# Cross-attention and a mixture of experts: splitting most expert weights inside the expert bodies, experts ordered by early counts

## The edit

The staging buffer goes. One area holds nine regions of half-split size; eight of them receive the raw float32 weights of the eight experts (bodies 4 to 11 of attention), and an expert's halves are written over a region that is free by then. The order of the experts is found on the chip: the counts of the first 10 pairs (not 12) sort them, fullest first, and the early table now covers 32 tiles (not 16), at least four for each place in the order by the code's own bookkeeping. Eight quarters of weights are split in the bodies 26 to 34 of attention, the other 24 in the expert bodies 2 to 25, and TensorE waits for an expert's four quarters before its first product. The tables hold regions in place of expert numbers. The hidden values' buffers move from the staging buffer into freed rows of x. VectorE, no longer POOL, copies the tokens' numbers into the rows. More bodies stand unrolled: the attention loop covers bodies 12 to 19 (before 12 to 27), the expert loop 28 to 67 (before 12 to 67).

```diff
-    EARLY, NE = 12, 16
+    EARLY, NE = 10, 32
+    FIRST = NE // E
...
-        w_hi = sb("w_hi", [P, E * 4, WPART], f16)
-        w_lo = sb("w_lo", [P, E * 4, WPART], f16)
+        wt = sb("wt", [P, (E + 1) * 2 * WE], f16)
+        w_raw = wt[:, :].bitcast(f32)
...
-        A_LOOP = (12, NT - 4)
+        A_LOOP = (12, 20)
-        F_LOOP = (12, (NF - 3) // 4 * 4)
+        F_LOOP = (28, (NF - 3) // 4 * 4)
+        SPLIT_A, SPLIT_F = SORT + 2, 2
+        def split_in(a, f):
+            n = a - SPLIT_A if a is not None else f - SPLIT_F + 8
+            if a is not None and n >= 4:
+                n = n - 1 if n > 4 else 32
+            return divmod(n, 4) if (0 <= n < 8 if a is not None else 8 <= n < 4 * E) else None
...   SP
+                if isinstance(i, int) and 4 <= i < 4 + E:
+                    load_weights(i - 4)
...   POOL
-                    nc.gpsimd.tensor_copy(notes(rows[:, wp, :, :].bitcast(i32), 1),
-                                          token[:, bass.ds(w * 2, 2)].unsqueeze(2).to_broadcast([P, 2, E]))
...   ACT, attention body
-                if part(0):
-                    ex = part(0)[0]
-                    for m in {0: (0,), 1: (0, 1), 2: (1, 2), 3: (2,)}[q]:
-                        act.wait_ge(w_loaded[m], ex * 16 + 16)
-                    nc.scalar.activation(one(w_hi, ex * 4 + q), stage[:, q * WPART:(q + 1) * WPART], ACT.Copy, scale=SW).then_inc(s["w_hi_ready"], 1)
+                if isinstance(i, int) and split_in(i, None):
+                    high_weights(*split_in(i, None))
...   ACT, expert body (between high(i) and the copy of yo(i - 2))
+                if isinstance(i, int) and split_in(None, i):
+                    high_weights(*split_in(None, i))
...   DVE
-                if q % 2 == 1 and part(-1):
-                    lower_weights(*part(-1))
+                if q % 2 == 1 and isinstance(i, int) and split_in(i - 1, None):
+                    low_weights(*split_in(i - 1, None))
...
+                    v.tensor_copy(notes(rows[:, wp, :, :].bitcast(i32), 1), token[:, bass.ds(w * 2, 2)].unsqueeze(2).to_broadcast([P, 2, E]))
...
+                if isinstance(i, int) and SORT <= i < SORT + 2:
+                    sort_steps(i - SORT)
...   DVE, new: 18 small operations in the bodies 24 and 25, most of them a chain
+            def sort_steps(n):
+                if n == 0:
+                    dve.wait_ge(s["base_ready"], EARLY)
+                    dve.wait_ge(s["x_freed"], 1)
+                    link2(v.tensor_tensor(full_i[:, :], base[0:1, EARLY % 2, :], region[0:1, :], ALU.subtract))
+                    link2(v.tensor_scalar(full[:, :], full_i[:, :], P.bit_length() - 1, None, ALU.logical_shift_right))
+                    link2(v.scalar_tensor_tensor(fullest[:, :], full[:, :], float(E), iota_e[0:1, :], ALU.mult, ALU.subtract))
+                    link2(v.tensor_tensor(more[:, :, :], all_places(fullest), fullest.unsqueeze(2).to_broadcast([1, E, E]), ALU.is_gt))
+                    link2(v.tensor_reduce(place[:, :], more[:, :, :], AX.X, ALU.add))
+                else:
...
...   DVE, expert body (after low_half(i) and the steps of the late table)
+                if isinstance(i, int) and split_in(None, i):
+                    low_weights(*split_in(None, i))
...   PE, up product of tile t
+                if isinstance(t, int):
+                    pe.wait_ge(s["w_lo_ready"], 4 * (min(t // FIRST, E - 1) + 1))
```

More of the change, by code:

```diff
@@ L138, in xattn_moe, with weights, unsplit @@
         done = sb("done", [1, E])
-        w_hi = sb("w_hi", [P, E * 4, WPART], f16)
-        w_lo = sb("w_lo", [P, E * 4, WPART], f16)
         WE = 4 * WPART
-        def weights(tile, ex, first, n):
-            flat = tile[:, :, :].rearrange("p a n -> p (a n)")
-            return flat[:, bass.ds(ex * WE + first, n)]
+        wt = sb("wt", [P, (E + 1) * 2 * WE], f16)
+        w_raw = wt[:, :].bitcast(f32)
+        tab_src = sb("tab_src", [1, E], i32)
+        tab_dst = sb("tab_dst", [1, E], i32)
+        def weights(half, region_n, first, n):
+            return wt[:, bass.ds(region_n * (2 * WE) + (half * WE + first), n)]
+        def unsplit(region_n, first, n):
+            return w_raw[:, bass.ds(region_n * WE + first, n)]
         taken = {"hi": 0, "lo": 0}
         def early(where, shape, half=False):
-            area = {"hi": w_hi, "lo": w_lo}[where][:, :, :].rearrange("p a n -> p (a n)")
+            area = wt[:, {"hi": 0, "lo": E * WE}[where]:{"hi": E * WE, "lo": 2 * E * WE}[where]]
             size = 1
@@ L191, in xattn_moe, with table @@
         vT_hi, vT_lo = (vT_all.bitcast(f16)[:, n * NP * NB * PADDED:(n + 1) * NP * NB * PADDED].rearrange("p (a b c) -> p a b c", a=NP, b=NB) for n in range(2))
[L193 to L196, removed]
         yo = x[:, 0:4, :]
+        FREED = 19
+        xf = x[:, :, :].rearrange("p t d -> p (t d)")
+        silu = xf[:, 4 * D:4 * D + F]
+        hid = xf[:, 6 * D:6 * D + 2 * F].rearrange("p (s f) -> p s f", s=2)
+        halves = xf[:, 10 * D:10 * D + 2 * F].bitcast(f16).rearrange("p (s n) -> p s n", s=2)
+        tables = [14 * D]
+        def table(*shape):
+            n = shape[0] * (shape[1] if len(shape) > 1 else 1)
+            tables[0] += n
+            assert tables[0] <= FREED * D
+            flat = xf[0:1, tables[0] - n:tables[0]]
+            return flat.rearrange("p (n m) -> p n m", n=shape[0]) if len(shape) > 1 else flat
+        more, is_at, by_place, by_place_2, by_place_3, upto_1 = (table(E, E) for n in range(6))
+        fullest, place, es, fs, rs, offn, hr, ts = (table(E) for n in range(8))
+        past_1, of_place_1 = (table(NE, E) for n in range(2))
+        eid_1, rowj_1, differs_1, note_1, hr_1 = (table(NE) for n in range(5))
         gT = a_hi[:, 0:2, :, :].rearrange("p b k n -> p (b k n)")[:, 0:8 * D].rearrange("p (s c n) -> p s c n", s=4, n=P)
@@ L213, in xattn_moe @@
         eid, rowj, spare = (prob[0:1, 1, n * NL:(n + 1) * NL] for n in range(3))
-        differs = prob[0:1, 1, 3 * NL + E * E:4 * NL + E * E]
+        differs, notej, hrj, spare_note = (prob[0:1, 1, 3 * NL + E * E + n * NL:3 * NL + E * E + (n + 1) * NL] for n in range(4))
+        of_place = pT[0:1, 0, 0:NL * E].rearrange("p (j e) -> p j e", e=E)
         ps = stack.enter_context(nc.psum_tensor("ps", [P, 8, 512], f32))
@@ L233, in xattn_moe @@
         hlo_ready down_ready yo_ready xn2_hi rows_filled issued_sp rows_complete
-        early_chain early_table early_rows""".split()
+        early_chain early_table early_rows sorted x_freed region_table""".split()
         s = {n: sem(n) for n in names}
@@ L288, in pair @@
                     return (w, w % 2) if (i - o) % 2 == 0 and 0 <= w < NW else None
-                def part(c):
-                    return divmod(i + c, 4) if 0 <= i + c < 4 * E else None
-                body(i, i % 4, lambda c: 0 <= i + c < NT, pair, part)
+                body(i, i % 4, lambda c: 0 <= i + c < NT, pair)
             for i in range(A_FIRST, A_LOOP[0]):
@@ L300, in pair @@
                         return (ii * 2 + h, h % 2) if (q - o) % 2 == 0 else None
-                    def part(c, q=q):
-                        return ii + (q + c) // 4, (q + c) % 4
-                    body(ii * 4 + q, q, lambda c: True, pair, part)
+                    body(ii * 4 + q, q, lambda c: True, pair)
             for i in range(A_LOOP[1], A_LAST + 1):
@@ L397, in _, with load_weights @@
                      w2_in.rearrange("e (k p) f -> e p k f", p=P)]
-            w_dst = [stage[:, m * KD * F:(m + 1) * KD * F].rearrange("p (k f) -> p k f", k=k) for m, k in enumerate((KD, KD, KF))]
-            for m in range(3):
-                sp.dma_start(w_dst[m], w_src[m][0]).then_inc(w_loaded[m], 16)
+            def load_weights(ex):
+                for m, k in enumerate((KD, KD, KF)):
+                    sp.dma_start(unsplit(ex, m * KD * F, KD * F).rearrange("p (k f) -> p k f", k=k), w_src[m][ex]).then_inc(w_loaded[m], 16)
             sp.wait_ge(s["consts_ready"], 3)
@@ L405, in _, with body @@
             sp.dma_start(out[T:T + P, :], pad[:, 0:D]).then_inc(s["spare_filled"], 16)
-            def body(i, q, live, pair, part):
+            def body(i, q, live, pair):
                 if live(-3):
@@ L410, in body @@
                     sp.wait_ge(s["x1_ready"], t + 1)
+                    if isinstance(i, int) and t == FREED:
+                        sp.wait_ge(s["x1_stored"], 16 * FREED)
+                        sp.sem_inc(s["x_freed"], 1)
                     sp.dma_start(out[bass.ds(t * P, P), :], one(x, t)).then_inc(s["x1_stored"], 16)
[L413 to L417, removed]
             def load(t, sl, r):
@@ L434, in first_loads, with attend_body @@
                     load(t, t, first[t])
-            def attend_body(i, q, live, pair, part):
-                body(i, q, live, pair, part)
+            def attend_body(i, q, live, pair):
+                body(i, q, live, pair)
                 if isinstance(i, int) and i == 0:
@@ L443, in attend_body @@
```

(115 more changed lines are left out.)

52 lines of the change are left out of this document (15 added, 37 removed).

## The computation

```python
x = x + xattn(layernorm(x), ctx_768)       # q = x@Wq, k,v = ctx@Wk,Wv; softmax(q k / 8) v @ Wo + bo
h = layernorm(x)
logits = h @ gate_kernel                   # 8 experts
w, idx = top_k(logits, 2); w = softmax(w)
y_e = (silu(h @ w0[e]) * (h @ w1[e])) @ wo[e]      # 256 -> 512 -> 256, for each expert
x = x + sum over the two chosen e of w_e * y_e
```

## Baseline

| | us |
|---|---|
| median of 3 runs (lowest to highest) | 525.87 (521.67 to 530.8) |
| profiled execution, own time | 522.97 |
| profiled execution, span | 521.0 |
| TensorE busy | 481.3 (92%) |
| VectorE busy | 295.3 (57%) |
| ScalarE busy | 303.8 (58%) |
| POOL busy | 263.3 (51%) |

### Its profile

The page is one execution under the profiler, slowest core; times in us unless marked ns, Lnnn a source line. Parts: engine busy times, 40 slices in busy tenths (PEclk is TensorE's granted clock), DMA queues, the critical chain, the costliest instruction groups (busy, mean ns, idle before and its releaser), DMA issues.

```text
span 521.0 us, 12737 instructions
## 1 busy us (share of the span) xinstructions
PE 481.3 (92%) x2940; PEld 315.6 (61%) x2941; DVE 295.3 (57%) x988; ACT 303.8 (58%) x949; POOL 263.3 (51%) x280
## 2 busy tenths in 40 slices
PE   8879899999999998689899999999999999999991
PEld 4547777777777776455455565565565556555551
DVE  1865799999999999875443333333333333333330
ACT  3555999999998997654334343434434444443440
POOL 9000227888888887766433433343343334344343
PEclk9968999999999999999999999999999999999995
DMA  8940034445543554368997978888888988888873
GB/s 246 313 132 1 0 126 152 135 155 157 185 143 114 172 184 129 91 153 158 211 150 117 141 122 139 133 138 128 126 133 141 138 133 134 126 133 142 129 105 50
DMA packets 159950, 71.86 MB, mean 138 GB/s; under 512 B 128892, under 2 KB 153137, under 8 KB 159921
## 3 DMA queue, kind: packets, MB, share of 16 engines
q1 hardware_dynamic: 135697, 52.66, 44.9%
q0 software_dynamic: 13424, 18.23, 20.4%
q10 hardware_dynamic: 10800, 0.63, 1.6%
HBM read 18.93 MB, written 24.64 MB: 84 GB/s over the span
## 4 chain that ended last, share of the span: by engine, by line
PE 44%; POOL 15%; issue 12%; DMA 8%; SPq 7%; DVE 7%; ACT 6%; POOLq 1%; ACTq 0%; DVEq 0%
PE ps L1126 13%; PE ps L1127 13%; PE ps L1128 13%; POOL expert_rows L519 8%; DMA a_hi<-stage 3%; POOL prob L549 3%; DMA out<-x,note 3%; SPq L469 2%; ACT prob L672 2%; SPq L423 2%; POOL r L527 2%; SPq L329 2%; DVE a_lo L787 1%; PE ps L1174 1%; PE ps L1173 1%
## 5 line engine op out<-in xcount | busy, mean ns | idle before, releaser
L1126 PE MATMUL ps<-w_hi,a_hi 128*128 x568 | 185.5, 327 | 11.0 <-DMA a_hi<-stage 8.2
L576 POOL DMA_INDIRECT out<-x,note x71 | 110.4, 1555 | 163.4 <-DMA out<-x,note 81.6
L1128 PE MATMUL ps<-w_hi,a_hi 128*128 x568 | 185.5, 327 | 0.0
L1127 PE MATMUL ps<-w_lo,a_hi 128*128 x568 | 185.4, 326 | 0.0
L987 DVE SCALAR_TENSOR_TENSOR stage<-ps,stage 128x512 f32<-128x512 f32 x71 | 49.1, 692 | 123.8 <-PE ps L1128 113.0
L716 ACT ACTIVATE stage<-stage 128x512 f16<-128x512 f32 x71 | 44.7, 630 | 97.4 <-DVE stage L987 95.5
L1126 PEld LDWEIGHTS ps<-w_hi,a_hi 128*128 128x128 f16 x568 | 55.6, 98 | 53.8 <-issue 19.0
L1215 PE MATMUL ps<-b_all,pT 128*128 128x264 f32 (+1 forms) x320 | 78.5, 392 | 8.2 <-DVE logit L938 6.5
L672 ACT ACTIVATE prob<-ps,bias 128x77 f32<-128x77 f32 x256 | 79.3, 346 | 10.5 <-DVE bias L965 10.4
L519 POOL DMA_INDIRECT expert_rows<-rows,row_at x64 | 70.9, 1108 | 17.5 <-issue 15.0
L991 DVE TENSOR_TENSOR stage<-stage 128x512 f16<-128x512 f32 x71 | 49.1, 692 | 50.9 <-ACT stage L716 50.9
(11 more groups left out here) (205 smaller groups left out, 605.1 us busy)
## 6 DMA issues: line engine op xcount, KB each, us to landing
stage<-in_L_ffn_w_kernel SPq DMA_DIRECT2D x16, 512.0 KB, 4.3
x<-in_x SPq DMA_DIRECT2D x4, 1024.0 KB, 11.3
stage<-in_L_ffn_wo_kernel SPq DMA_DIRECT2D x8, 512.0 KB
out<-x SPq DMA_DIRECT2D x32, 128.0 KB
expert_rows<-pad SPq DMA_DIRECT2D x11, 136.0 KB, 5.8
a_hi<-expert_rows SPq DMA_TRANSPOSE x71, 3.6
a_hi<-stage SPq DMA_TRANSPOSE x71, 3.4
note<-expert_rows ACTq DMA_DIRECT2D x71, 1.0 KB
```

Of the source, the lines that this page charges most:

```text
L576: nc.gpsimd.indirect_dma_start(out[:, :], bass.IndirectOffsetOnAxis(ap=note_u[:, sl, 1:2], axis=0), yo[:, sl, :], None, compute_op=ALU.add ...
L1126: mm(dst, hi, w_hi_, start=first, stop=False)
L1127: mm(dst, hi, w_lo_, start=False, stop=False)
L1128: return mm(dst, lo, w_hi_, start=False, stop=final)
```

## A guess before measuring

It took TensorE's 5.0 us a tile (POOL 4.9) to bound mid-attention. Gains of 8 and 2 us, less 1.5 us for the sort and 1 us for the tail, net 7.5 us: 518.4 us, range 510 to 526.

## Timing with the edit

Change in run time: +1.7%.

| | before | after |
|---|---|---|
| median (lowest to highest), us | 522.58 (520.21 to 530.8), 20 runs | 532.41 (528.08 to 543.09), 20 runs |
| ratio, 95% interval | | 1.0166 [1.0139, 1.0194] |
| profiled span, us | 521.0 | 536.3 |
| TensorE / VectorE / ScalarE / POOL busy, us | 481.3 / 295.3 / 303.8 / 263.3 | 485.2 / 302.6 / 304.0 / 259.2 |

The change made the kernel slower by 1.7%. The ratio compares the fast executions alone (so the loss is 1.66% of 522.58 us, 8.7 us, where the medians differ by 9.8 us), and the execution of after that was profiled took 538.0 us and isn't one of them, so the losses read from its trace are larger than the usual ones.

The account below looks back on a forecast made before the run.

Parts of the forecast that it names:

- I expect nothing lost there: Expert stage: 3.9 us bodies have room for 0.87 and 0.95 us more of split work, so loss nothing.
- The way to a slower kernel that the prediction named: Expert bodies: splits delay hidden values or output copy, TensorE waits; 22.8 us more, 541 us; slower by over 2%: 0.07.
- A tile can thus go from 5.3 to about 5.0 us, not to 4.4: Middle of attention: VectorE and ScalarE fall to about 4.1 us, TensorE keeps 5.0; 0.33 us gained in 24 tiles.
- 8 + 2 us: Attention: 8 us gained over 24 tiles, plus an estimated 2 us in first bodies, where ScalarE also carries the setup.
- The sort, counted at 1.5 us: Two attention bodies without a split: 18 small operations of about 0.2 us each, counted as 1.5 us lost.
- the tail, counted at 1 us: Tail of attention: three quarters split there, where chains are open, counted as 1 us lost.

## Looking back

### Why the prediction was wrong

The main cause: the kernel became 1.7% slower (1.0166 [1.0139, 1.0194], 8.7 us) because VectorE now loads the numbers of the weights' regions into registers, and works out addresses from them, in the bodies that split weights. For six of the eight experts these bodies lie in the expert stage. With constants in place of these loads, on VectorE and ScalarE, and everything else as changed, the kernel took 0.9995 [0.9945, 1.0045] of the time before; with constants on VectorE alone, 1.0023 [0.9982, 1.0063]. Loads and address arithmetic went away together in these runs; their shares aren't separated.

- **The expert stage, "I expect nothing lost there": wrong, and the step that failed.** The prediction set 0.95 and 0.87 us of work against bodies of 3.9 us in which VectorE was busy 35% and ScalarE 43%. That work does fit: with constants for the regions, VectorE split the same 24 quarters in the same 23.0 us, and the kernel was no slower than before. What the sum put at nothing is time that no busy share holds. The diff's two `value_load`s in each first quarter of an expert, with the address arithmetic on the loaded registers, held VectorE 1.5 to 2.0 us behind ScalarE's half; with the wait for that half, which ScalarE's own loads delay, it stood idle 1.5 to 3.4 us at a time. In front of the 24 quarters it stood idle 20.3 us with the loads and 0.9 us without. The chain of work that ended last runs from these loads over the next tile's hidden values and the DMA that turns them to TensorE, which waited 13.3 us for that DMA in 236 to 345 us, 5.9 us with constants, 3.5 us before the change. Some loss that isn't the loads' may remain: from the output copy of expert tile 0 to that of tile 30 the traces have 134.6 us for the changed kernel, 123.8 with constants, 124.4 with constants and without the splits' work, and 120.6 before. What those last 3 us are isn't shown.
- **The clock, which the prediction didn't count, fell in the profiled execution, but the loss of 1.7% isn't the clock's.** There, after a wait of 2.67 us, TensorE's up products started 0.43 us apart instead of 0.21 us, the lower of its two levels (1.2 for 2.4 GHz), and in 236 to 345 us the granted clock was 0.97, where it was 1.00 with constants and 1.00 before. Over the executions that the ratio of 1.0166 compares, the mean granted clock of the changed kernel was 0.978; the kernel before, timed beside the experiments, had 0.979.
- **The way to a slower kernel that the prediction named, the splits delaying the hidden values so that TensorE waits, was the right place and the wrong price.** It charged the splits' work, 24 x 0.95 us, for 541 us. With that work taken away as well as the loads the time was 1.0022 [0.9977, 1.0067], no less than with the work. With the loads left and the work taken away it was 1.0105 [1.0024, 1.0185], too wide to say how far the loads hurt without the work.
- **Attention, "A tile can thus go from 5.3 to about 5.0 us, not to 4.4": right in its mechanism, too large in its gain.** From tile 0 to tile 25 the changed kernel took 124.6 us, 4.98 us a tile, with TensorE busy 98% in 130 to 160 us. Before it took 130.1 us, which is 5.20 us a tile and not the 5.3 that the prediction got from matmuls in two windows. So 5.5 us were gained in all, first bodies included, where the prediction counted 8 + 2 us. Of these some 1.5 us can be the unrolling's: the kernel before with the longer unrolled code alone took 128.6 us for the same tiles (one profiled execution of each). The sum also started from 525.9 us, a median of 3 runs; 20 runs gave 522.58 us.
- **The sort, counted at 1.5 us, and the tail, counted at 1 us, were too cheap.** The step from tile 25 to 26, with the sort (16 operations in the diff, not 18), took 7.6 us against 5.4 before and 5.2 with the sort left out. From tile 26 to 31 the changed kernel took 29.5 us, 27.9 before and 28.6 with constants, so the loads cost here too. At the last tile of attention 1.8 us of the gain were left, and the first output copy of the expert stage was 1.1 us later than before: 2.9 us lost in the tail. So of the 5.5 us nothing reached the expert stage. Without loads and without the sort the ratio was 0.9973 [0.9933, 1.0013]: whether the rest of the change then gains anything isn't settled, the less so as the unrolling alone gave 0.9941.
- **The longer unrolled code, which the prediction didn't count, costs nothing:** the kernel before with that unrolling alone took 0.9941 [0.9899, 0.9983].

On the price of the loads, the Trainium skill (DMA: Bandwidth & Descriptors, section "Latency and other measured facts") gives a floor of about 600 ns for one tensor_load. The trace disagrees, and it decides: the 16 loads on VectorE took 0.30 to 0.77 us each (median 0.31 for the first of a pair, 0.57 for the second), and those on ScalarE 0.27 to 0.98 us. What a pair cost VectorE, 1.5 to 2.0 us, is thus in good part the register operations and gaps around the loads.

### What to carry to other kernels

When work moves to an engine with room, price what the diff adds that no busy share counts: register loads and address arithmetic. Look for it in the profile as "issue" idle time in front of the line and as loads listed under the line that makes them, and follow the chain that ended last to see whether something that TensorE needs stands behind it in the same engine's order. Choosing the addresses so that they are constants took the cost away here; loading the registers earlier, where the engine waits anyway, is another way, which no run here tried. A gain on a path where several engines are nearly equally busy is worth only the gap to the next of them, and later steps can take it back.

### What was not expected of the hardware

- Two register loads and what goes with them held VectorE 1.5 to 2.0 us in an expert body, though a load by itself took 0.30 to 0.77 us; ScalarE stood idle 0.6 to 1.3 us before its half. With an address from registers that were already loaded, VectorE stood 0.27 to 0.29 us in front of 17 of the other 18 quarters, and next to nothing with constants (0.9 us for all 24).
- Unrolling 24 more bodies (8 of attention, 16 of the expert stage) made the kernel before 0.6% faster (0.9941 [0.9899, 0.9983]). The Trainium skill (Runtime: NRT & Kernel Launch, section "Instruction fetch mechanics") says that a taken branch to a target outside the window of fetched instructions makes the engine wait for a fetch, and names this as a reason to unroll. The sign agrees; no run here separates the fetch from what else the loops do.
